# A graph network on one core: the order of transposes, copies and products in each node step, and two pieces of ScalarE work moved

### Which function is being tuned?

```python
def _layer(h, src, dst, norm, n_nodes, W, b, g, be):
    h = h @ W
    msg = h[src] * norm[:, None]
    h = jax.ops.segment_sum(msg, dst, num_segments=n_nodes) + b
    h = jnp.tanh(h)
    mu = jnp.mean(h, axis=-1, keepdims=True)
    var = jnp.mean(jnp.square(h - mu), axis=-1, keepdims=True)
    return (h - mu) * jax.lax.rsqrt(var + LN_EPS) * g + be
...
h = jnp.maximum(_layernorm(x), 0.0)
x = x + two_layers(h, edge_index, W0, b0, g0, be0, W1, b1, g1, be1)
h = jnp.maximum(_layernorm(x), 0.0)
concat = jnp.concatenate([h[src], h[dst], edge_attr], axis=-1)
gated = sigmoid(concat @ W_e + b_e) * softplus(concat @ W_n + b_n)
x = x + h + segment_sum(gated, dst) / clip(edge_count, 1.0)
```

### What was edited?

In a node step the second-norm unit (`tp3`, `ut3`, `w1z`) is now transposed, copied and multiplied first and the new rows (`tp1`, `ut1`, `w0`) last, where before the new rows came first. The `w1e` product of the second edge pass and its tanh move from the end of a step behind the matmuls of `busy` and the second tanh of the next one. `count_even` moves from the middle of a ScalarE step to its end. `busy` gets 4 matmuls for 2 in the second edge pass and 1 for 2 in the steps without an edge pass.

```diff
@@ -939,12 +939,12 @@
 
             def node_copies(t):
 
+                if (t - 4).within(NU):
+                    copy_ut(0, DA, node.s_tp3, node.s_ut3, t - 4, 4)
+                if (t - 2).within(NU):
+                    copy_ut(1, DA, node.s_tp2, node.s_ut2, t - 2)
                 if t.within(NU):
                     copy_ut(0, DA, node.s_tp1, node.s_ut1, t)
-                if (t - 2).within(NU):
-                    copy_ut(1, DA, node.s_tp2, node.s_ut2, t - 2)
-                if (t - 4).within(NU):
-                    copy_ut(0, DA, node.s_tp3, node.s_ut3, t - 4, 4)
 
             def node_first(t):
 
@@ -1007,10 +1007,14 @@
                 if (t - 2).within(EU + 1):
                     copy_ut(3, DA, e2.s_tp3, e2.s_ut3, t - 2)
 
-            def tanh2(t):
+            def first_copies2(t):
 
                 if t.within(EU + 1):
                     copy_ut(2, DZ, e2.s_tp1, e2.s_ut1, t)
+
+            def tanh2(t):
+
+                if t.within(EU + 1):
                     tanh(e2.a2[:, t.slot], 2, fct2[:, t.slot, :, 1], e2.s_q1, e2.s_a2, t, 1 if t.number == EU else G)
 
             def count_even(s):
@@ -1035,9 +1039,10 @@
             def step(s):
                 a, b = s - S1, s - S2
                 relu_x(node, s, NU)
+                first_copies2(b - 1)
                 node_second(s - 1)
+                tanh2(b - 1)
                 relu_x(edge, a, EU)
-                count_even(s - 1)
                 node_out(s)
                 node_copies(s)
                 edge_out(a)
@@ -1047,7 +1052,7 @@
                 node_first(s)
                 target_copies(a)
                 edge_tanhs(a)
-                tanh2(b)
+                count_even(s - 1)
 
             run_steps(act, step)
 
@@ -1128,33 +1133,37 @@
             pe.wait_ge(s_idx.sem, 1)
 
             def node_turns(t):
-                c, a1 = node, t - 2
+                c, a1, a2 = node, t - 2, t - 4
+                if a2.within(NU):
+                    pe.wait_ge(c.s_a2_std.sem, c.s_a2_std.upto(a2))
+                    if (t - 1).within(NU):
+                        pe.wait_ge(c.s_ut1.sem, c.s_ut1.upto(t - 1))
+                    elif (a2 - 1).exists:
+                        pe.wait_ge(c.s_ut3.sem, c.s_ut3.upto(a2 - 1))
+                    turn(c.a2[:, a2.slot], 0, DA, c.s_tp3)
+                if a1.within(NU):
+                    pe.wait_ge(c.s_a1_std.sem, c.s_a1_std.upto(a1))
+                    turn(c.a1[:, a1.slot, :, 0:DA], 1, DA, c.s_tp2)
+
+            def node_products(t):
+                c, a2 = node, t - 4
+                if a2.within(NU):
+                    pe.wait_ge(c.s_ut3.sem, c.s_ut3.upto(a2))
                 if t.within(NU):
                     pe.wait_ge(c.s_relu.sem, c.s_relu.upto(t))
                     pe.wait_ge(c.s_u.sem, c.s_u.upto(t))
+                    if not a2.within(NU) and (t - 1).exists:
+                        pe.wait_ge(c.s_ut1.sem, c.s_ut1.upto(t - 1))
                     turn(c.u[:, t.c % 2], 0, DA, c.s_tp1)
-                if a1.within(NU):
-                    pe.wait_ge(c.s_a1_std.sem, c.s_a1_std.upto(a1))
-                    turn(c.a1[:, a1.slot, :, 0:DA], 1, DA, c.s_tp2)
-
-            def node_products(t):
-                c, a2 = node, t - 4
+                if a2.within(NU):
+                    if (a2 - 1).exists:
+                        pe.wait_ge(c.s_x1.sem, c.s_x1.upto(a2 - 1))
+                    product(1, w1z, c.s_q3, of=4)
                 if t.within(NU):
                     pe.wait_ge(c.s_ut1.sem, c.s_ut1.upto(t))
-                if a2.within(NU):
-                    pe.wait_ge(c.s_a2_std.sem, c.s_a2_std.upto(a2))
-                    if not t.within(NU) and (a2 - 1).exists:
-                        pe.wait_ge(c.s_ut3.sem, c.s_ut3.upto(a2 - 1))
-                    turn(c.a2[:, a2.slot], 0, DA, c.s_tp3)
-                if t.within(NU):
                     if (t - 3).exists:
                         pe.wait_ge(c.s_a2.sem, c.s_a2.upto(t - 3))
                     product(0, w0, c.s_q1)
-                if a2.within(NU):
-                    pe.wait_ge(c.s_ut3.sem, c.s_ut3.upto(a2))
-                    if (a2 - 1).exists:
-                        pe.wait_ge(c.s_x1.sem, c.s_x1.upto(a2 - 1))
-                    product(1, w1z, c.s_q3, of=4)
 
             def node_second(t):
                 c, a1 = node, t - 2
@@ -1223,10 +1232,13 @@
                     m = 1 if t.number == EU else G
                     pe.wait_ge(e2.s_u.sem, e2.s_u.upto(t))
                     turn(e2.u[:, t.c % 2], 2, DZ, e2.s_tp1, m)
+
+            def product2(t):
+                if t.within(EU + 1):
                     pe.wait_ge(e2.s_ut1.sem, e2.s_ut1.upto(t))
                     if (t - 1).exists:
                         pe.wait_ge(e2.s_a2.sem, e2.s_a2.upto(t - 1))
-                    product(2, w1e, e2.s_q1, m)
+                    product(2, w1e, e2.s_q1, 1 if t.number == EU else G)
 
             def fetch(s):
 
@@ -1245,8 +1257,6 @@
 
                 if (s - 1).exists:
                     pe.wait_ge(node.s_ut1.sem, node.s_ut1.upto(s - 1))
-                if (s - 5).exists:
-                    pe.wait_ge(node.s_ut3.sem, node.s_ut3.upto(s - 5))
                 for _ in range(n if s.number != 0 else 0):
                     pe.matmul(TPS[0][:, :], ident[0:DA, :], ut[0:DA, 0, :], start=True, stop=True)
 
@@ -1255,9 +1265,10 @@
                 if (s - S1).within(EU):
                     busy(s, 5)
                 elif (s - S2).within(EU):
-                    busy(s, 2)
+                    busy(s, 4)
                 elif s.within(NU):
-                    busy(s, 2)
+                    busy(s, 1)
+                product2(t - 1)
                 node_turns(s)
                 edge_turns(a)
                 if a.number == EU + 1:
```

More of the change, by code:

```diff
@@ L1008, in copies2 @@
                     copy_ut(3, DA, e2.s_tp3, e2.s_ut3, t - 2)
+            def first_copies2(t):
+                if t.within(EU + 1):
+                    copy_ut(2, DZ, e2.s_tp1, e2.s_ut1, t)
             def tanh2(t):
                 if t.within(EU + 1):
-                    copy_ut(2, DZ, e2.s_tp1, e2.s_ut1, t)
                     tanh(e2.a2[:, t.slot], 2, fct2[:, t.slot, :, 1], e2.s_q1, e2.s_a2, t, 1 if t.number == EU else G)
@@ L1130, in node_turns @@
             def node_turns(t):
-                c, a1 = node, t - 2
-                if t.within(NU):
-                    pe.wait_ge(c.s_relu.sem, c.s_relu.upto(t))
-                    pe.wait_ge(c.s_u.sem, c.s_u.upto(t))
-                    turn(c.u[:, t.c % 2], 0, DA, c.s_tp1)
+                c, a1, a2 = node, t - 2, t - 4
[6 more added lines that the diff above has]
+                    turn(c.a2[:, a2.slot], 0, DA, c.s_tp3)
                 if a1.within(NU):
@@ L1141, in node_products @@
                 c, a2 = node, t - 4
+                if a2.within(NU):
+                    pe.wait_ge(c.s_ut3.sem, c.s_ut3.upto(a2))
+                if t.within(NU):
+                    pe.wait_ge(c.s_relu.sem, c.s_relu.upto(t))
+                    pe.wait_ge(c.s_u.sem, c.s_u.upto(t))
+                    if not a2.within(NU) and (t - 1).exists:
+                        pe.wait_ge(c.s_ut1.sem, c.s_ut1.upto(t - 1))
+                    turn(c.u[:, t.c % 2], 0, DA, c.s_tp1)
+                if a2.within(NU):
+                    if (a2 - 1).exists:
+                        pe.wait_ge(c.s_x1.sem, c.s_x1.upto(a2 - 1))
+                    product(1, w1z, c.s_q3, of=4)
                 if t.within(NU):
                     pe.wait_ge(c.s_ut1.sem, c.s_ut1.upto(t))
-                if a2.within(NU):
-                    pe.wait_ge(c.s_a2_std.sem, c.s_a2_std.upto(a2))
-                    if not t.within(NU) and (a2 - 1).exists:
-                        pe.wait_ge(c.s_ut3.sem, c.s_ut3.upto(a2 - 1))
-                    turn(c.a2[:, a2.slot], 0, DA, c.s_tp3)
-                if t.within(NU):
                     if (t - 3).exists:
```

### Where does the old version spend its time?

One profiled execution on the slowest core, in us unless ns is written; L12 is line 12 of the kernel. 1 busy time (PEld: TensorE's weight loads), 2 busy tenths in 40 slices (PEclk: granted clock), 3 DMA queues, 4 the chain that ended last, 5 costly groups with the idle time before them and its releaser, 6 DMA issues.

```text
span 2695.3 us, 56917 instructions
## 1 busy us (share of the span) xinstructions
PE 2222.6 (82%) x12878; PEld 1775.3 (66%) x12878; DVE 2116.5 (79%) x9938; ACT 2084.8 (77%) x6438; POOL 1195.3 (44%) x1489
## 2 busy tenths in 40 slices
PE   3888878889888888888888888888888888688985
PEld 2777757666666666766666666666666666576764
DVE  6777779998999999878777777776888887466664
ACT  2778859998999999876666666667888888477775
POOL 0000046766776765033333333320666661066665
PEclk9888879999999999888888878889999999699897
DMA  5232224444444444334444444443677774366663
GB/s 169 86 100 89 70 73 129 142 124 131 134 140 125 142 126 139 103 119 128 135 134 131 135 133 136 136 130 101 178 198 193 193 198 133 85 163 163 165 161 92
DMA packets 441327, 361.19 MB, mean 134 GB/s; under 512 B 273621, under 2 KB 428528, under 8 KB 441028
## 3 DMA queue, kind: packets, MB, share of 16 engines
q1 hardware_dynamic: 409591, 327.13, 40.0%
q0 software_dynamic: 31584, 32.51, 6.0%
HBM read 220.67 MB, written 161.66 MB: 142 GB/s over the span
## 4 chain that ended last, share of the span: by engine, by line
ACT 39%; PE 38%; DVE 13%; issue 8%; DMA 1%; SPq 1%; DVEq 0%; POOL 0%; ACTq 0%; POOLq 0%
PE q L1097 21%; ACT node_h L906 9%; PE tp L1092 8%; ACT ut L894 6%; ACT node_a L899 4%; PE tp L1251 4%; ACT node_u L920 3%; ACT e_h L906 2%; ACT ud L928 2%; ACT edge_u L920 2%; PE q L1303 2%; ACT edge_h L906 2%; ACT sums L1029 1%; ACT L1082 1%; DVE sums L1754 1%
## 5 line engine op out<-in xcount | busy, mean ns | idle before, releaser
L894 ACT COPY ut<-tp 97x512 f32<-97x512 f32 (+1 forms) x836 | 464.6, 588 | 202.5 <-PE tp L1092 200.9
L1251 PE MATMUL tp<-ut,ident 97*128 97x512 f32 x1074 | 546.3, 646 | 0.0
L899 ACT ACTIVATE node_a<-q,rstd_all 128x96 f32<-128x96 f32 x1568 | 406.7, 347 | 70.8 <-PE q L1097 70.0
L1092 PE MATMUL tp<-ident,node_a 128*97 128x128 f32 x1568 | 260.2, 291 | 166.5 <-ACT ut L894 164.2
L1733 DVE SCALAR_TENSOR_TENSOR node_x<-q,rstd_all,node_x 128x96 f32<-128x96 f32 x784 | 243.7, 311 | 168.3 <-PE q L1097 168.3
L1097 PE MATMUL q<-w,ut 97*128 97x96 f32 x2354 | 316.9, 278 | 37.3 <-ACT ut L894 36.4
L1092 PEld LDWEIGHTS tp<-ident,node_a 128*97 128x97 f32 x1568 | 199.9, 172 | 203.7 <-ACT ut L894 161.1
L1251 PEld LDWEIGHTS tp<-ut,ident 97*128 97x128 f32 x1074 | 205.5, 205 | 179.8 <-issue 179.8
L906 ACT ACTIVATE node_h<-node_x,node_nb,rstd_all 128x96 f32<-128x96 f32 x784 | 304.3, 478 | 24.8 <-DVE node_nb L1662 24.4
L1097 PEld LDWEIGHTS q<-w,ut 97*128 97x128 f32 x2354 | 290.8, 194 | 49.3 <-ACT ut L894 44.6
L1097 PE MATMUL q<-w1z,ut 97*128 97x96 f32 x1962 | 283.1, 289 | 44.5 <-ACT ut L894 44.5
(11 more groups left out here) (289 smaller groups left out, 4586.7 us busy)
## 6 DMA issues: line engine op xcount, KB each, us to landing
node_x<-in_x_dram SPq DMA_DIRECT2D x392, 192.0 KB, 3.3
out_dram<-node_o SPq DMA_DIRECT2D x196, 192.0 KB
sum_tab<-sums SPq DMA_DIRECT2D x98, 192.0 KB, 1.9
hs<-h_src SPq DMA_DIRECT2D x98, 192.0 KB, 3.2
xd<-src_rows SPq DMA_DIRECT2D x25, 512.0 KB, 3.9
z_src<-edge_a SPq DMA_DIRECT2D x49, 196.0 KB, 2.9
z_dst<-ad SPq DMA_DIRECT2D x49, 196.0 KB, 3.0
zs<-z_src SPq DMA_DIRECT2D x49, 196.0 KB, 2.5
```

Of the source, the lines that this page charges most:

```text
L894: nc.scalar.copy(ut[0:n, k if to is None else to, :], TPS[k][0:n, :]).then_inc(ready.sem, 1)
L899: i = nc.scalar.activation(to[:, g, 0:D], qv(k, g), ACT.Tanh, scale=scale[:, g:g + 1])
L1092: i = pe.transpose(TPS[k][0:n, g * P:(g + 1) * P], rows[:, g, :], ident[:, :])
L1251: pe.matmul(TPS[0][:, :], ident[0:DA, :], ut[0:DA, 0, :], start=True, stop=True)
```

### How long did it take before?

| what | value |
|---|---|
| time, median of 3 runs | 2701.15 us (2697.75 to 2706.63) |
| the profiled execution's own time, and its span | 2697.05 us, 2695.3 us |
| TensorE matmul, VectorE, ScalarE, GpSimd busy | 82%, 79%, 77%, 44% |
| chain of waits | ScalarE 39%, TensorE 38%, VectorE 13%, issue 8% |

### Did it help?

Change in run time: +12.1%.

The changed kernel took 3024.64 us (median of 4 runs, 3023.24 to 3033.42) against 2699.45 us before (median of 4): a ratio of 1.1207, 95% interval 1.1175 to 1.1239. It is slower by 325 us. The profiled execution took 3033.42 us, its span is 3031.6 us.

A forecast was written before the change was run, and what follows sets the result against it. ScalarE was taken as the limit in steps without an edge pass, ScalarE and VectorE over 90% busy in the first edge pass; 2701 + 60 + 45 - 15 + 15 gave about 2805 us, range 2695 to 2900 us.

The forecast's parts named there:

- the sign: Whole kernel: forecast slower, chance 0.75, against faster 0.19 and within 0.3% 0.06.
- the new node order in the steps without an edge pass: Some 65 steps without an edge pass: second-norm product ahead delays ScalarE's first tanh about 0.95 us each, +60 us.
- the late counts: Page search: next page fetch waits for counts now behind the first tanh, 12.3 against 10.4 us, 24 steps, +45 us.
- Both clauses: Second edge pass: a full-clock step loses 0.8 us, but more filler should hold the clock; stage called -15 us.
- the clock term: Node steps: one filler fewer may drop TensorE's clock, +15 us, uncertain up to +100.
- the two terms: Steps without an edge pass: +60 us for the later first tanh and +15 us for one filler fewer.
- The other side: Second edge pass at full clock, steps from 13.7 to 12 us, later tanh absorbed elsewhere: 2630 us; faster 0.19.

### Why the forecast had the sign but not the size

The kernel was forecast to slow by 104 us, to 2805 us with a range up to 2900 us, and slowed by 325 us, to 3025 us. The costs of the new node order in the steps without an edge pass and of the late counts came out near their sizes. The second edge pass, forecast to gain 15 us, lost 168 us, and the first, forecast to hardly move, lost 32 us.

**The main cause: four fillers for two in the second edge pass.** The fillers are the matmuls of `busy`, which compute nothing that is used. With two of them and all else as changed, the kernel took 2852 us instead of 3025 us, and the pass fell from 845 to 680 us, its time of before (678 us). So about half of the whole loss is these two matmuls a step, in front of the moved product. The forecast had worked this step out: the product behind four fillers (3.8 us at full clock), less a copy, a relu and a tanh that now overlap (3.0 us), would cost a full-clock step 0.8 us; and more filler would hold the clock, so that the stage would gain 15 us. Both clauses failed, the second with the wrong sign. The granted clock of the stage fell, from 0.85 to 0.71. The fillers take 5.08 us, some 2.9 us of it at half clock (1.2 GHz). Beside them ScalarE has only the copy and the tanh, 1.6 us together, as the relu is done before they begin. The step grew by 3.3 us, not by 0.8. The fillers lie on the ring between a transpose and the product that ScalarE's tanh waits for, so that every one of them delays ScalarE's copies and with them the products that do the work: the tanh waits 208 us for that product over the whole pass, against 79 us before and 101 us with two fillers.

The place of the product is the smaller part. With the product issued ahead of the four fillers, which is its place on TensorE before the change, the wait of the tanh fell to 1.18 us in the step that was compared, but the next copy waited 4.12 us for the transposes behind the fillers, and the pass still took 771 us. With two fillers the place costs nothing: 680 us with the product behind them, 712 us with the pass's whole part as it was before. Nor is it the new order of the node step: with that put back alone, the pass took 831 us.

The mean clock does not by itself set the time: it is 0.78 both with two fillers (680 us) and with the product ahead of four (771 us). Within one step of 17.1 us it goes from 0.57 over the first part of the fillers to 1.00 and, behind a wait of 1.89 us for ScalarE's copies, to 0.52, step after step. The Trainium skill, in "TensorE: Matmul & The Clock Gate", section "A second HAM failure mode: psum-queue depth-cycling", tells of a kernel where TensorE idles briefly between groups of matmuls so often that its clock goes back and forth between half and full rate. This trace agrees in the clock's going back and forth; that the short waits are its reason here is not shown. With the product ahead of the fillers TensorE no longer waits 1.9 us there, and 30 of 50 steps still run at about 0.70. Why the clock falls where it does stays open.

**The order of the node step: the wait right, the clock term near by luck.** The forecast said that the second-norm product, put in front of the first product, would delay ScalarE's first tanh by 0.95 us in the steps without an edge pass, +60 us, and that one filler fewer might drop the clock there, +15 us. In a step at full clock the tanh's wait grew from 0.28 to 1.22 us, 0.94 us. The steps with held rows grew by 1.34 us on average, as some twenty of the fifty take 9 us or more, at a clock of 0.66 to 0.69. With the order alone put back and the single filler kept, they took 368 us, against 364 us before the change and 432 us after, and the clock was 0.97 against 0.81. So under the old order one filler is enough, and it was the new order that let the clock fall, not the lost filler by itself; whether a second filler would hold the clock under the new order no run tests. The held rows and the 11 steps behind them lost 79 us, close to the 75 us of the two terms together, in part by luck, as the clock term was put on another cause.

**The first edge pass: forecast to hardly move, it lost 32 us.** ScalarE and VectorE were busy over 90% of it, and the forecast took that as cover for TensorE's order; it was none. The order alone put back gave 719 us, against 717 us before; the kernels that keep the new order lost 18 to 32 us. Six of the changed kernel's steps take 18.5 us at a clock near 0.63, where the longest step before took 16.8 us.

**The search: right, with a second cause that was not seen.** The forecast put +45 us on counts that the next page fetch waits for; it lost 51 us. Both step times had been put too low by about a microsecond (10.4 and 12.3 us forecast, 11.4 and 13.5 us measured), which cancels in the difference. But the late counts are not the only sufficient cause: with the counts alone put back the search still took 312 us, with the order alone put back 325 us, and with both put back 272 us. The late counts and the new order each lengthen the search by themselves, and their costs do not add.

**The other side, that of a faster kernel,** rested on fillers that fill idle time, and on steps of 12 us at full clock. The fillers would have had to stand in the wait for ScalarE's copies; they stand ahead of it, and the wait is still there behind them. The short steps do occur in one kernel: with the product ahead of the four fillers, 14 of 50 steps took 12.2 to 12.5 us at a clock of 1.00, in runs between steps of 17 us. What starts and ends such a run is open.

### What carries over to other kernels?

A matmul that is there only to hold the clock delays whatever stands behind it in TensorE's queue; where another engine waits for that, it is not free, and here two more of them cost 3.3 us a step. Price it at half clock as well: two fillers took 1.91 us at full clock and 3.67 us at half. A wait of TensorE itself may be the better place for it, but no run here puts one there. In a ring of engines in strict order, moving one product ahead of another was a loss for the reader of the second, even though the sum of work was the same: look for the reader that has no slack, not for the one that gains. When two edits each lengthen the same ring, putting one back shows little; put both back before calling either harmless.

### What did the hardware show that was not expected?

More matmuls went with a lower granted clock: in the second edge pass 0.71 with four fillers against 0.78 with two, and TensorE's modelled busy share 88% against 85%. So a high busy share does not show a full clock: the same four products take 1.03 to 1.10 us at full clock and 1.92 us at half, and count as busy for all of it. Four fillers took 5.08 us where the clock was at half for the first 2.9 us of them, and 6.33 us where it was at half for the first 5.4 us, against 1.91 us for two at full clock.
